# Second attention of a two-layer kernel: two projections moved to other groups, two maxima ahead of the values, the last chunk scaled per head at its end

### Which function is being tuned?

```python
q = jnp.einsum('bsm,hmd->bshd', x, W_Q) + b_Q
k = jnp.einsum('bsm,hmd->bshd', x, W_K) + b_K
v = jnp.einsum('bsm,hmd->bshd', x, W_V) + b_V
scores = jnp.einsum('bqhd,bkhd->bhqk', q, k) / jnp.sqrt(jnp.float32(D_HEAD))
scores = jnp.where(causal, scores, jnp.float32(-jnp.inf))
pattern = jax.nn.softmax(scores, axis=-1)
z = jnp.einsum('bhqk,bkhd->bqhd', pattern, v)
attn_out = jnp.einsum('bqhd,hdm->bqm', z, W_O) + b_O
...
x = x + attn_out * g
```

### Which lines change?

In every pair's list the projection of the next pair's chunk 0 goes from group 3 to the end of group 2, and that of chunk 2 from group 6 to the end of group 7; groups 3 and 6 keep their totals. Two maximum units stand ahead of the first value unit, and group 0 has six maxima in place of eight. For the last chunk the sums are formed as one column per head and query tile (eight matmuls that load the sums and move one column of ones), z is mixed unscaled and per head (eight matmuls of 64 rows), and ScalarE and VectorE multiply the two heads' products by their reciprocals and add them.

```diff
-        MAXIMA = [8, 6, 6, 8, 8] + [(3, 5, 2, 5, 5, 2, 5, 5, 5, 3)[k % LAPS] for k in range(5, GROUPS - 5)] + [0] * 5
+        MAXIMA = [6, 6, 6, 8, 8] + [(3, 5, 2, 5, 5, 2, 5, 5, 5, 3)[k % LAPS] for k in range(5, GROUPS - 5)] + [0] * 5
...
-                 [("mix", 0, 0), ("turn", 0, 2)],
-                 [("project", 1, 0)],
+                 [("mix", 0, 0), ("turn", 0, 2), ("project", 1, 0)],
+                 [],
                  [("project", 1, 1)],
                  [("turn", 0, 3), ("mix", 0, 1)],
-                 [("project", 1, 2)],
-                 [("mix", 0, 2), ("turn", 1, 0)],
+                 [],
+                 [("mix", 0, 2), ("turn", 1, 0), ("project", 1, 2)],
...
-            first = TC + sum(MAXIMA[:k])
+            first = TC + AHEAD + sum(MAXIMA[:k])
...
-        BEFORE = [("value", 0, 0)]
+        AHEAD = 2
+        BEFORE = TILES[TC:TC + AHEAD] + [("value", 0, 0)]
...
-                width = 2 if u[0] in WIDE or u == LAST[-1] else 1
+                width = 4 if u == LAST[-1] else 2 if u[0] in WIDE else 1
...
+                if g == FINAL:
+                    for j in range(TC):
+                        for m in range(2):
+                            last = nc.tensor.matmul(to[0][:, 2 * j + m:2 * j + m + 1],
+                                                    acc[:, g % 2, m, j * P:(j + 1) * P], sh.ones[:, 0:1],
+                                                    start=True, stop=True)
...
+                if g == FINAL:
+                    pe.wait_ge(z_copied, g + 1)
+                    for j in range(TC):
+                        for m in range(2):
+                            last = nc.tensor.matmul(to[2 * (j // TH) + m][:, j * P:(j + 1) * P], z[HALF[m], g % 2, j * P:(j + 1) * P],
+                                                    wo[HALF[m], hp, :], start=True, stop=True)
+                        if j % TH == TH - 1:
+                            last.then_inc(final_mixed, 1)
+                    return
...
+            act.wait_ge(final_scaled, 1)
+            for part in range(HALVES):
+                act.wait_ge(final_mixed, part + 1)
+                for j in range(part * TH, (part + 1) * TH):
+                    last = nc.scalar.activation(inv[:, j * P:(j + 1) * P],
+                                                banks_of(("mix", NP - 1, NC - 1))[2 * part][:, j * P:(j + 1) * P], ACT.Copy,
+                                                scale=inv_final[:, 2 * j:2 * j + 1])
+                last.then_inc(final_scaled, 1)
...
-            def scale_final(part):
...
-                link(nc.vector.tensor_tensor(product, mixed.rearrange("p (t d) -> p t d", d=D), sh.g[:, tiles, :], ALU.mult))
+                dve.wait_ge(final_scaled, 2 + part)
+                for j in range(part * TH, (part + 1) * TH):
+                    last = nc.vector.scalar_tensor_tensor(out=inv[:, j * P:(j + 1) * P], in0=mixed[:, j * P:(j + 1) * P],
+                                                          scalar=inv_final[:, 2 * j + 1:2 * j + 2],
+                                                          in1=inv[:, j * P:(j + 1) * P], op0=ALU.mult, op1=ALU.add)
+                link(last)
+                link(nc.vector.tensor_tensor(product, product, sh.g[:, tiles, :], ALU.mult))
...
-            scale_final(0)
-            scale_final(1)
+            wait_filled(dve, ("total", FINAL, None))
+            nc.vector.reciprocal(inv_final[:, :], banks_of(("total", FINAL, None))[0][:, 0:2 * TC]).then_inc(final_scaled, 1)
+            dve.wait_ge(final_scaled, 1)
             finish_final(0)
             finish_final(1)
```

More of the change, by code:

```diff
@@ L1407, in between_and_attention1 @@
         inv = sb("inv", [P, C])
+        inv_final = sb("inv_final", [P, 2 * TC])
         attn = sh.xa[:, :, 0:D]
@@ L1640, in total @@
                     pe.wait_ge(summed, CHUNK_LAST[g] + 1)
-                for m in range(2):
-                    last = nc.tensor.matmul(to[0][HALF[m], :], sh.ones[:, 0:W], acc[:, g % 2, m, :],
-                                            start=True, stop=True)
+                if g == FINAL:
[4 more added lines that the diff above has]
+                                                    start=True, stop=True)
+                else:
+                    for m in range(2):
+                        last = nc.tensor.matmul(to[0][HALF[m], :], sh.ones[:, 0:W], acc[:, g % 2, m, :],
+                                                start=True, stop=True)
                 last.then_inc(unit_filled, 1)
@@ L1648, in mix @@
                 g = hp * NC + qc
-                if g != FINAL:
-                    pe.wait_ge(scaled, g + 1)
-                for j in range(TC):
[L1652 to L1659, removed]
+                if g == FINAL:
+                    pe.wait_ge(z_copied, g + 1)
+                    for j in range(TC):
+                        for m in range(2):
+                            last = nc.tensor.matmul(to[2 * (j // TH) + m][:, j * P:(j + 1) * P], z[HALF[m], g % 2, j * P:(j + 1) * P],
[3 more added lines that the diff above has]
+                    return
+                pe.wait_ge(scaled, g + 1)
+                for j in range(TC):
+                    last = nc.tensor.matmul(to[0][:, j * P:(j + 1) * P], z[:, g % 2, j * P:(j + 1) * P], wo[:, hp, :],
+                                            start=True, stop=True)
+                last.then_inc(unit_filled, 1)
             def scores(s):
@@ L2059, in base_final @@
                 link(nc.vector.tensor_tensor(attn[:, at, :], attn[:, at, :], sh.x[:, at, :], ALU.add))
-            def scale_final(part):
[L2062 to L2068, removed]
             def finish_final(part):
                 tiles = slice(T - TC + part * TH, T - TC + (part + 1) * TH)
[L2072 to L2075, removed]
-                link(nc.vector.tensor_tensor(product, mixed.rearrange("p (t d) -> p t d", d=D), sh.g[:, tiles, :], ALU.mult))
+                at = slice(part * TH * P, (part + 1) * TH * P)
+                mixed = banks_of(("mix", NP - 1, NC - 1))[2 * part + 1]
+                product = inv[:, at].rearrange("p (t d) -> p t d", d=D)
+                dve.wait_ge(final_scaled, 2 + part)
[5 more added lines that the diff above has]
+                link(nc.vector.tensor_tensor(product, product, sh.g[:, tiles, :], ALU.mult))
                 nc.vector.tensor_tensor(attn[:, tiles, :], product, attn[:, tiles, :], ALU.add).then_inc(result_done, 1)
```

### What did one profiled run look like?

The page is one execution under the profiler, slowest core; times in us unless marked ns, Lnnn a source line. Parts: engine busy times, 40 slices in busy tenths (PEclk is TensorE's granted clock), DMA queues, the critical chain, the costliest instruction groups (busy, mean ns, idle before and its releaser), DMA issues. The chain is left out here.

```text
span 1374.9 us, 26581 instructions
## 1 busy us (share of the span) xinstructions
PE 1294.0 (94%) x9840; PEld 678.0 (49%) x9840; DVE 1005.1 (73%) x1785; ACT 790.5 (57%) x1414; POOL 695.1 (51%) x529
## 2 busy tenths in 40 slices
PE   5879999999999999989999999999999999999997
PEld 3753222222222247655555655555655555655554
DVE  7667888888888876766766766766766766666868
ACT  5476777877887875444444544454544454444443
POOL 4101060100100022558787688787688777678771
PEclk9899999999999999999999999999999999999999
DMA  1532320000000000000000000000000000000000
GB/s 37 170 109 80 110 50 1 2 1 1 2 2 1 2 0 2 0 1 1 1 1 1 1 1 1 2 1 2 1 1 1 2 0 1 2 1 1 1 16 16
DMA packets 18171, 21.56 MB, mean 16 GB/s; under 512 B 7784, under 2 KB 15872, under 8 KB 16512
## 3 DMA queue, kind: packets, MB, share of 16 engines
q1 hardware_dynamic: 18048, 19.88, 4.5%
HBM read 14.63 MB, written 5.24 MB: 14 GB/s over the span
## 5 line engine op out<-in xcount | busy, mean ns | idle before, releaser
L1583 POOL TENSOR_TENSOR acc<-acc,prob 128x1024 f32<-128x1024 f32 (+3 forms) x250 | 494.4, 1977 | 86.7 <-ACT prob L1895 47.1
L2018 DVE TENSOR_REDUCE part_max<-psum 128x1 f32<-128x512 f32 (+3 forms) x640 | 353.5, 605 | 159.8 <-PE psum L1620 81.6
L1895 ACT ACTIVATE prob<-psum 128x1024 f32<-128x1024 f32 (+3 forms) x273 | 242.3, 899 | 275.8 <-PE psum L1676 269.9
L695 DVE TENSOR_SCALAR w<-psum 128x512 f32<-128x512 f32 x472 | 304.8, 686 | 59.1 <-PE psum L544 46.1
L644 ACT ACTIVATE w<-psum 128x512 f32<-128x512 f32 x552 | 293.9, 600 | 81.6 <-PE psum L544 81.3
L1695 PE MATMUL psum<-prob,v_both 128*64 128x512 f32 (+3 forms) x1280 | 250.2, 532 | 0.6 <-POOL prob L1551 0.6
L564 PE MATMUL psum<-w,v_cols 128*32 128x512 f32 x1536 | 204.1, 604 | 0.0
L1695 PEld LDWEIGHTS psum<-prob,v_both 128*64 128x64 f32 x1280 | 87.6, 137 | 145.4 <-issue 134.4
L1673 PE MATMUL psum<-q_rows,k_lo 64*128 64x512 f32 (+3 forms) x640 | 122.8, 364 | 0.0
L1676 PE MATMUL psum<-max_rows,ones_r 64*128 64x512 f32 (+3 forms) x640 | 122.3, 362 | 0.0
L544 PEld LDWEIGHTS psum<-q_rows,k_rows 32*128 32x128 f32 x768 | 40.1, 181 | 154.0 <-ACT w L644 148.2
(11 more groups left out here) (320 smaller groups left out, 1762.6 us busy)
## 6 DMA issues: line engine op xcount, KB each, us to landing
q_rows<-q_dram SPq DMA_DIRECT2D x12, 256.0 KB
k_rows<-k_dram SPq DMA_DIRECT2D x3, 1024.0 KB
x<-in_L_attn_x SPq DMA_DIRECT2D x4, 256.0 KB, 3.9
mask<-in_L_ffn_attention_mask SPq DMA_DIRECT2D x1, 1024.0 KB, 6.2
q_dram<-x_high SPq DMA_DIRECT2D x1, 1024.0 KB, 7.1
q_dram<-x_low SPq DMA_DIRECT2D x1, 1024.0 KB, 7.2
k_dram<-q_rows SPq DMA_DIRECT2D x1, 1024.0 KB, 9.3
k_dram<-k_rows SPq DMA_DIRECT2D x1, 1024.0 KB, 6.2
```

The costliest lines, as they stand in the source:

```text
L695: nc.vector.tensor_scalar(w[:, s % WR, 2 * m + 1, :], pair_bank[n % RING][1], 0.0, None, ALU.max)\
L1583: nc.gpsimd.tensor_tensor(sums, sums, prob[:, s % PR, :, q0:C], ALU.add).then_inc(summed, 1)
L1895: last = nc.scalar.activation(prob[:, s % PR, :, q0:C], sh.psum[:, first:first + 2, q0:C], ACT.Exp, scale=SCALE)
L2018: free(nc.vector.tensor_reduce(part_max[:, m, i, c:c + 1], src[m][:, 0:cols], AX_X, ALU.max), unit, m)
```

### How long did it take before?

| | |
|---|---|
| time of three runs | 1377.05, 1377.86, 1377.87 us |
| profiled execution: own time, span | 1376.82 us, 1374.9 us |
| TensorE matmul busy over the span | 1294.0 us (94%) |
| VectorE, ScalarE, GpSimd busy | 73%, 57%, 51% |
| TensorE busy, 760 to 868 us | 103.76 of 108.00 us |
| TensorE idle before L1673, from 430 us on, ended by VectorE part_max (PE and its weight loads) | 20.7 us in 25 places, 7.8 us in 12 |
| granted TensorE clock 543 to 545, 545 to 547, 547 to 551, 551 to 553, 553 to 555 us | 1.00, 0.67, 0.50, 0.63, 1.00 |
| granted TensorE clock 1364 to 1375 us | 0.69 |

### Did it help?

The kernel needs nearly the same time, 0.37% less.

The changed kernel took 1372.14 us (median of six runs, 1370.90 to 1372.78) against 1377.45 us before (six runs, 1376.12 to 1378.38): a ratio of 0.9963, 95% interval 0.9953 to 0.9973, or 5.3 us less. The forecast was 1367.8 us, 10 us less. The profiled execution took 1372.78 us with a span of 1370.8 us.

A forecast was written before the change was run, and what follows sets the result against it. TensorE was taken to bound the second attention, busy 103.76 of 108 us of a middle pair, so only waits and low clock count. Savings of 6.5 + 2.5 + 1.1 = 10.1 us gave 1367.8 us, range 1363.0 to 1373.5.

The forecast's parts named there:

- the projections' part: Groups 3 and 6: reciprocal starts some 1.1 us earlier, ending TensorE's 0.67 and 0.59 us waits; 6.5 us, at most 8.2.
- the start: Second attention's first exponential: 1 us less TensorE waiting, half a chance the clock stays up (its fall costs 3 us); 2.5 us.
- the end: Last chunk, from the total's start to VectorE's last end: 7.66 us before, shortened by cheaper total and mixing passes; 1.1 us saved.
- The strongest way to the slow side: Group 7's projection delays group 8's maxima, more scores on split banks: 1 us in 13 groups, no gain; 1388 us; slower 0.04.

### Why was the prediction right in its direction and nearly twice too large?

Forecast were 10.1 us less, measured were 5.3. The main cause: the projections' part was forecast at 6.5 us, and it stayed at 2.8 because VectorE's scaling of z, brought forward, ran into GpSimd's running sum and was held by it. With nothing to hold the scaling the move was worth 10.2 us.

Read from the two profiled executions, the gain is made of 2.8 us from the moved projections, 1.9 us from the start and 1.3 us from the end, less 1.1 us for one clock fall that the changed one has more: 4.9 us. These two executions are only 4.0 us apart, as the changed one came to the second attention 0.9 us later, through a layer that the change does not touch.

**The move of the projections: the wait was found rightly, the gain was not.** The forecast was that with the projection out of groups 3 and 6 the reciprocal would start some 1.1 us earlier and the waits of 0.67 and 0.59 us would vanish in 13 groups. The reciprocal did start 0.90 us earlier. The step that failed is the silent one that came next, that everything behind the reciprocal would move with it. The scaling multiplies two SBUF tensors. It took 0.69 us in groups 3 and 6 before, and with the change 1.3 us in group 3 and 1.8 us in group 6; in a middle pair it ended 0.54 and 0.55 us after GpSimd's additions, over which it now lay. The waits became 0.39 and 0.82 us.

Of the 2.8 us that were left, 6 x 0.27 = 1.6 come from the wait that shrank in group 4. In the same six pairs groups 2 and 3 together are also 0.2 us shorter (19.25 us became 19.06 in the middle one), 1.3 us in all. No wait went there; it is the projection itself, which adds 1.38 us to TensorE's time in its new place, directly behind the turning of maxima, and added 1.58 us in its old one. Why is open. In groups 6 and 7 these 0.2 us and the wait that grew by 0.23 us cancel: 166.59 us over seven pairs before, 166.80 after. The forecast had no such term, and put the move at 8.2 us at most; with the reciprocal in PSUM it was worth more.

That GpSimd's additions are the cause, and not an engine that is behind with its work, is shown by a kernel that has the changed kernel's order of units and leaves the reciprocal in PSUM (the total's bank is then let go after the scaling): the scaling took 0.69 us in all 31 chunks, 18 of them over the same additions, the two waits were gone, and the time was 1361.55 us. Made to the kernel before, the same edit left the waits in these groups as they were and gave 3.9 us in all, nearly all of it where a scaling had taken 1.4 to 1.6 us already. Those rows stood in the trace from the start: 26 of the 31 scalings of before took 0.69 us, four took 1.40 to 1.45 and one 1.56. I took the median for the duration and did not ask what the long ones lay beside.

The Trainium skill's page "SBUF — State Buffer", section "Who interferes with whom", states that a VectorE instruction with two SBUF inputs contends with a GpSimd instruction that reads SBUF, that this contention is an exclusive lock, and that the order of issue decides who is blocked. The traces agree: the scaling, issued while an addition ran, ended 0.54 us after the additions in group 3 and 0.55 us in group 6, and with one input in PSUM it was not held.

**The start: the size came near by luck.** The forecast was 1 us less waiting for the first exponential, and half a chance that the clock stays up, which was to save some 3 us: together 2.5 us. Measured: 17.90 us became 15.97, 1.9 us less. The waiting did not shrink: 1.72 + 0.40 us became 1.26 + 0.90, as the turning of the maxima now waits for the last of them. By this account the gain is the clock's alone, and its fall had cost 1.9 us, not 3. It stayed at 2.4 GHz in the three profiled kernels with the two maxima ahead (15.94 to 15.97 us each) and fell to 1.2 GHz in the three without (17.86 to 17.90 us), so it was no accident of one execution. What the order changed is that a wait of 1.72 us, followed by one of 0.40, became one of 1.26 and a later one of 0.90. Which property of them decides was not tried.

**The end: near by two errors that cancel.** Forecast 1.1 us, measured 1.3. The estimate of 0.13 us for a pass that moves one column was close (sixteen took 1.92 us); for the mixing it was twice too long, as sixteen passes of 64 rows took 1.16 us in all. So the mixing ended 3.0 us after the total's start, not 4.2. What follows it was counted too short by nearly as much: 3.35 us instead of 2.3, as VectorE has eight operations there, four scalings among them, and four were counted. The clock has a part too. In the kernel before it fell ahead of the last mixing, whose second four passes took 1.22 us at the lower level while VectorE waited 0.52 us; in the changed kernel it fell only behind the last matmul. How much of the 1.3 us is due to that was not tried.

**The strongest way to the slow side**, maxima of group 8 held up by the projection in group 7 and more scores on split banks, did not happen: group 8 was as long as before in every pair (9.31 and 9.30 us in the middle one), and ScalarE read the scores in two instructions, as it does on split banks, in 46 steps where it was 47.

**What no step counted.** TensorE's wait of 1.65 us or more in group 1 stands in four pairs of each of the four kernels without the PSUM edit. After it the clock fell in none of the four in the profiled execution of the kernel before, in one of the changed kernel, in two with the projections alone, and in one with the projections put back: 1.1 to 1.2 us each time. In the two kernels with the reciprocal in PSUM the longest of these waits is 0.97 us, and it fell in none. A wait of 1.64 to 1.66 us in group 3 of the last pair, which all six kernels have, was never followed by a fall. With the projections alone two such falls, 2.45 us, hid a gain of 2.8 us in the total: 1377.18 us against 1377.59, with a mean granted clock of 0.985 in eight of ten runs where the kernel before had 0.988 or more in 19 of 22. What decides between a fall and none after equal waits stays open.

### What carries over to other kernels?

An operation that is brought forward meets other work there: before counting on the gain, look at what other engines run at the new time, above all GpSimd where a VectorE operation reads two SBUF tensors, and look at the longest durations of its line, not the median. If one of its operands comes out of PSUM anyway, leaving it there kept the operation free here, and made the changed kernel 10.6 us faster where the change itself was worth 5.3. Where a change of a few microseconds is tested alone, add up the groups it acts on in the profile, as two short clock falls elsewhere can hide it.

### What did the hardware show that was not expected?

- A 128x512 multiplication of two SBUF tensors on VectorE, 0.69 us alone, took up to 1.85 us beside GpSimd's additions; one with a PSUM input took 0.69 us beside them. Started inside an addition, the held one ended 0.55 us after it, in 46 of 46 cases. The reciprocal of a 128x512 tile written back to its own PSUM bank took 3.36 us, as into SBUF (3.35).
- Matmuls of 64 rows with 128 columns, alternating between the two halves of the array's rows, took 1.16 us for sixteen passes at a granted clock of 1.00; eight passes of 128 rows took the same 1.16 us. Sixteen that load 128x128 and move a single column took 1.92 us.
- At the end of the changed kernel with the reciprocal in PSUM, the last part took 6.86 us instead of 6.36; the granted clock was 0.50 from 1353 us on there, and the sixteen mixing passes took 2.08 us instead of 1.16:

```profile
1352.93 2.08 PE L1661 MATMUL psum<-wo,z 64*128 64x128 f32 x16
```
